# Target messages laid over the first layer's intermediate, and packed PSUM banks in the edge stage

## The diff under test

`msg_t` now lies in the same HBM as `h1`. Rows that are read before they are written hold old values of `h1`, which are finite. Only the rest behind `h1` is filled with zeros, in the set-up. In the edge stage the four chunks of a group, of 384 columns each, lie end to end in three PSUM banks of 512 columns, where each chunk had a bank of its own; matmuls that would cross a bank are cut there. The rectified target side `ftr` moves from two buffers in SBUF to one in the two freed banks.

```diff
@@ -114,6 +114,8 @@
         longer, early, due = sb("longer", [P, EP // P]), sb("early", [P, GROUPS - CG]), sb("due", [P, GROUPS // CG - 1])
         ends = sb("ends", [P, 2, GROUPS], i32)
         node, node_lo, node_hi = (sb(x, [P, GROUPS], i32) for x in ("node", "node_lo", "node_hi"))
+        blank = sb("blank", [RUN, (EP + RUN) * MSG_W // RUN - EP * D // RUN])
+        blank_ok, blank_out = sem("blank_ok"), sem("blank_out")
         falls, span, wide = sb("falls", [P, EP // P]), sb("span", [P, GROUPS]), sb("wide", [P, GROUPS])
         bad, bad2, bad_all = (sb(x, [P, 1]) for x in ("bad", "bad2", "bad_all"))
         w_in, k_in, o_in, zeroed, split, rowf_ok, rowf_out, made, chain, checked, bad_ok, bad_all_ok = (
...
@@ -132,6 +134,9 @@
                 sp.dma_start(m.cols[:, :], d.cols).then_inc(w_in, 16)
                 sp.dma_start(m.w2t[:, :], d.w2t).then_inc(w_in, 16)
                 sp.wait_ge(w_in, 48)
+                sp.wait_ge(blank_ok, 1)
+                sp.dma_start(d.rest, blank[:, :]).then_inc(blank_out, 16)
+                sp.wait_ge(blank_out, 16)
 
             @block.gpsimd
             def _(g):
...
@@ -139,6 +144,7 @@
                        allow_small_or_imprecise_dtypes=True)
                 g.iota(m.iota_p[:, :], [[0, 1]], base=0, channel_multiplier=1,
                        allow_small_or_imprecise_dtypes=True).then_inc(made, 1)
+                g.memset(blank[:, :], 0.0).then_inc(blank_ok, 1)
                 g.memset(m.ones[:, :], 1.0)
                 for t in (m.ident, m.before, m.after):
                     g.memset(t[:, :], 0.0).then_inc(zeroed, 1)
...
@@ -983,7 +989,6 @@
     ctx, sb, pb, sem = scope(nc, "thirdo")
     R = 4
     LAG_UP, LAG_PART = 2, 3
-    BLANK_ROWS = EP // P // (CG * 7)
     with ctx:
         h1 = [sb(f"h1{p}", [P, GE]) for p in range(R)]
         hr = [sb(f"hr{p}", [P, GE]) for p in range(R)]
...
@@ -992,7 +997,6 @@
         low = [sb(f"low{p}", [P, P]) for p in range(R)]
         high = [sb(f"high{p}", [P, NB]) for p in range(R)]
         part = [sb(f"part{q}", [P, WIN]) for q in range(2)]
-        blank = sb("blank", [P, BLANK_ROWS, MSG_W])
         sums = sb("sums", [P, NP_])
         ps = [pb(f"ps{p}", [P, CG, D]) for p in range(R)]
         ps_n = pb("ps_n", [P, NB])
...
@@ -1001,7 +1005,6 @@
         (relued, mm, up_ok, onehot, counted, summed, part_ok, taken, zeroed, deg_ok, turned, kept, passed) = (
             sem(x) for x in ("relued", "mm", "up_ok", "onehot", "counted", "summed", "part_ok", "taken", "zeroed",
                              "deg_ok", "turned", "kept", "passed"))
-        blank_ok, blank_out = sem("blank_ok"), sem("blank_out")
 
         def started(n, lag):
             return not (isinstance(n, int) and n <= lag)
...
@@ -1023,11 +1026,9 @@
                         sp.wait_ge(relued, n - R)
                     sp.dma_start(h1[p][:, :], d.h1[:, ds(i * (R * GE) + p * GE, GE)]).then_inc(h1_in[p], 16)
                 groups(sp, body)
-                sp.wait_ge(blank_out, 16 * CG * 7)
 
             @block.gpsimd
             def _(g):
-                g.memset(blank[:, :, :], 0.0).then_inc(blank_ok, 1)
                 for p in range(R):
                     g.memset(ohw[p][:, :, :], 0.0).then_inc(zeroed, 1)
                 g.memset(sums[:, :], 0.0).then_inc(zeroed, 1)
...
@@ -1088,10 +1089,6 @@
                                          scale=m.scale1[:, 0:1]).then_inc(relued, 1)
                     if started(n, LAG_PART):
                         bring((p - LAG_PART) % R, n - LAG_PART)
-                act.wait_ge(blank_ok, 1)
-                rows_of = d.msg_of[1][0:EP, :].rearrange("(p j r) f -> p j r f", p=P, r=BLANK_ROWS)
-                for j in range(CG * 7):
-                    act.dma_start(rows_of[:, j, :, :], blank[:, :, :]).then_inc(blank_out, 16)
                 groups(act, body)
                 for n in range(GROUPS - LAG_PART + 1, GROUPS + 1):
                     bring((n - 1) % R, n)
...
@@ -1565,7 +1562,6 @@
         pick = [sb(f"pick{p}", [P, GE]) for p in range(R)]
         rows = [sb(f"rows{p}", [P, CG, TN_W]) for p in range(R)]
         fs = [sb(f"fs{p}", [P, CG, 2 * D]) for p in range(2)]
-        ftr = [sb(f"ftr{p}", [P, CG, 2 * D]) for p in range(2)]
         prod = sb("prod", [P, CG, 2 * D])
         msg = [[sb(f"msg{w}{p}", [P, CG, MSG_W]) for p in range(R)] for w in range(2)]
         to = [sb(f"to{p}", [P, CG], i32) for p in range(R)]
...
@@ -1575,7 +1571,8 @@
         off, score, under, weight = sb("off", [P, RUN]), *(sb(x, [P, RUN, HEADS]) for x in ("score", "under", "weight"))
         most, top, fall, corr, wsum, den = (sb(x, [P, HEADS]) for x in ("most", "top", "fall", "corr", "wsum", "den"))
         part, old = sb("part", [P, D]), sb("old", [P, D])
-        ps = [pb(f"ps{p}", [P, CG, BANK]) for p in range(2)]
+        ps = [pb(f"ps{p}", [P, CG, 3 * D]) for p in range(2)]
+        ftr = pb("ftr", [P, CG, 2 * D])
         (w_in, picked, mm, added, sv_ok, joined, tv_ok, prod_ok, msg_ok, passed, passed_sp, zero_ok,
          zero_out) = (
             sem(x) for x in ("w_in", "picked", "mm", "added", "sv_ok", "joined", "tv_ok", "prod_ok",
...
@@ -1679,13 +1676,26 @@
             def _(pe):
                 pe.wait_ge(w_in, 32)
 
+                per_bank = BANK // D
+
+                def opens(c, part):
+
+                    return (c * 3 + part) % per_bank == 0
+
+                def in_banks(c, a, b):
+
+                    cut = [x for x in range(a + 1, b) if opens(c, x)]
+                    return zip([a] + cut, cut + [b])
+
                 def join(p, n):
 
                     pe.wait_ge(picked, n)
                     pe.wait_ge(sv_ok, n)
                     for c in range(CG):
-                        last = nc.tensor.matmul(ps[p % 2][:, c, 0:3 * D], pick[p][:, c * P:(c + 1) * P], win[p][:, :],
-                                                start=False, stop=True, skip_group_check=True)
+                        for a, b in in_banks(c, 0, 3):
+                            last = nc.tensor.matmul(ps[p % 2][:, c, a * D:b * D], pick[p][:, c * P:(c + 1) * P],
+                                                    win[p][:, a * D:b * D], start=False, stop=True,
+                                                    skip_group_check=True)
                     last.then_inc(joined, 1)
 
                 def body(i):
...
@@ -1696,9 +1706,11 @@
                             pe.wait_ge(tv_ok, n - 2)
                         for c in range(CG):
                             nc.tensor.matmul(ps[p % 2][:, c, 0:D], ft[p][:, c * P:(c + 1) * P], wt[:, :],
-                                             start=True, stop=False, skip_group_check=True)
-                            last = nc.tensor.matmul(ps[p % 2][:, c, D:3 * D], fe[p][:, c * P:(c + 1) * P], we[:, :],
-                                                    start=False, stop=False, skip_group_check=True)
+                                             start=opens(c, 0), stop=False, skip_group_check=True)
+                            for a, b in in_banks(c, 1, 3):
+                                last = nc.tensor.matmul(ps[p % 2][:, c, a * D:b * D], fe[p][:, c * P:(c + 1) * P],
+                                                        we[:, (a - 1) * D:(b - 1) * D], start=opens(c, a), stop=False,
+                                                        skip_group_check=True)
                         last.then_inc(mm, 1)
                         if not (first(i) and p == 0):
                             join((p - 1) % R, n - 1)
...
@@ -1769,7 +1781,7 @@
 
                     v.wait_ge(added, n)
                     v.wait_ge(tv_ok, n)
-                    step(v, nc.vector.scalar_tensor_tensor(prod[:, :, :], fs[p % 2][:, :, :], 0.0, ftr[p % 2][:, :, :],
+                    step(v, nc.vector.scalar_tensor_tensor(prod[:, :, :], fs[p % 2][:, :, :], 0.0, ftr[:, :, :],
                                                            ALU.max, ALU.mult), prod_ok, n)
                     for w in range(2):
                         nc.vector.tensor_reduce(msg[w][p][:, :, D:MSG_W],
...
@@ -1840,10 +1852,10 @@
                         if p == 1 and not (isinstance(i, int) and i < LATE):
                             run_weights(i - LATE + 1)
                         act.wait_ge(joined, n)
-                        if not (first(i) and p < 2):
-                            act.wait_ge(prod_ok, n - 2)
+                        if not (first(i) and p == 0):
+                            act.wait_ge(prod_ok, n - 1)
                         for half in range(2):
-                            nc.scalar.activation(ftr[p % 2][:, :, half * D:(half + 1) * D],
+                            nc.scalar.activation(ftr[:, :, half * D:(half + 1) * D],
                                                  ps[p % 2][:, :, (1 - half) * D:(2 - half) * D],
                                                  ACT.Relu)
                         if not first(i):
...
@@ -2524,8 +2536,11 @@
```

(7 more changed lines are left out.)

## The computation

```python
# layer 0: edge MLP with batch norms, summed by target
h = concat([x[src], x[dst]]) @ W1.T + b1
h = relu(batchnorm(h, g1, be1))
h = h @ W2.T + b2
x_out = segment_sum(relu(batchnorm(h, g2, be2)), dst)
# layer 1: attention over edges in both directions and self loops
q = relu(concat([x[node_i], stf]) @ Wq + bq)          # 2 heads of 64
k = relu(concat([x[node_j], ef, et]) @ Wk + bk)
v = concat([x[node_j], ef, et]) @ Wv + bv
scores = segment_softmax(sum(q * k) * SCALE, node_i)
out_emb = segment_sum(scores * v, node_i)
h = relu(concat([out_emb, x]) @ W1 + b1) @ W2 + b2
```

## Baseline

| | before |
| --- | --- |
| time, median of three runs | 4809.94 us (4796.91 to 4814.52) |
| profiled execution, its time | 4810.19 us |
| its span | 4808.5 us |
| TensorE busy | 3759.1 us (78%) |
| VectorE busy | 3251.0 us (68%) |
| GpSimd busy | 2780.3 us (58%) |
| ScalarE busy | 1443.4 us (30%) |
| mean granted TensorE clock | 0.794 |
| HBM read, written | 772.44 MB, 231.75 MB |

### Its profile

One profiled execution on the slowest core, in us unless ns is written; L12 is line 12 of the kernel. 1 busy time (PEld: TensorE's weight loads), 2 busy tenths in 40 slices (PEclk: granted clock), 3 DMA queues, 4 the chain that ended last, 5 costly groups with the idle time before them and its releaser, 6 DMA issues. The chain is left out here.

```text
span 4808.5 us, 71423 instructions
## 1 busy us (share of the span) xinstructions
PE 3759.1 (78%) x14335; PEld 2370.2 (49%) x14335; DVE 3251.0 (68%) x7860; ACT 1443.4 (30%) x2607; POOL 2780.3 (58%) x2708
## 2 busy tenths in 40 slices
PE   4877777787819996688787878887778888857995
PEld 2666555563319994344444444444444444423443
DVE  4777777776716775456666666666666666668996
ACT  1666666665504443211111111111111111110001
POOL 1777777771001113677777777777777777761110
PEclk8777888878959998777777777777777777768997
DMA  5777777776694443677777776777777777757773
GB/s 159 190 192 189 194 192 191 192 194 249 215 425 154 131 131 118 180 209 209 223 207 224 207 226 206 230 217 213 220 210 222 210 226 209 223 179 293 303 302 98
DMA packets 542275, 1005.03 MB, mean 209 GB/s; under 512 B 132753, under 2 KB 336786, under 8 KB 525586
## 3 DMA queue, kind: packets, MB, share of 16 engines
q0 software_dynamic: 115040, 475.92, 31.3%
q1 hardware_dynamic: 344690, 361.70, 27.5%
q10 hardware_dynamic: 82496, 166.91, 9.3%
HBM read 772.44 MB, written 231.75 MB: 209 GB/s over the span
## 5 line engine op out<-in xcount | busy, mean ns | idle before, releaser
L1632 POOL DMA_INDIRECT edgeso_rows<-tn,edgeso_idx x784 | 892.1, 1138 | 247.2 <-issue 238.1
L1639 POOL DMA_INDIRECT msg_s<-edgeso_msg,edgeso_to x784 | 878.2, 1120 | 246.3 <-issue 238.2
L679 POOL DMA_INDIRECT firsto_gs<-ta,firsto_idx x784 | 769.3, 981 | 308.4 <-issue 223.4
L1698 PE MATMUL edgeso_ps<-edgeso_wt,edgeso_ft 64*128 64x128 f32 x1568 | 496.3, 407 | 418.4 <-ACT edgeso_msg L1851 399.0
L1700 PE MATMUL edgeso_ps<-edgeso_we,edgeso_fe 128*128 128x256 f32 x1568 | 773.8, 587 | 0.0
L1687 PE MATMUL edgeso_ps<-edgeso_win,edgeso_pick 128*128 128x384 f32 x1568 | 739.2, 630 | 40.6 <-DVE edgeso_msg L1797 40.5
L1698 PEld LDWEIGHTS edgeso_ps<-edgeso_wt,edgeso_ft 64*128 64x128 f32 x1568 | 310.3, 246 | 831.8 <-issue 722.3
L1846 ACT ACTIVATE edgeso_ftr<-edgeso_ps 128x512 f32<-128x512 f32 x392 | 212.7, 595 | 1463.6 <-PE edgeso_ps L1687 1463.1
L1795 DVE TENSOR_TENSOR edgeso_fs<-edgeso_ps,edgeso_rows 128x1024 f32<-128x1024 f32 x196 | 239.3, 1221 | 527.5 <-DMA edgeso_rows<-tn,edgeso_idx 473.3
L1687 PEld LDWEIGHTS edgeso_ps<-edgeso_win,edgeso_pick 128*128 128x128 f32 x1568 | 411.8, 264 | 331.4 <-issue 232.6
L719 PEld LDWEIGHTS firsto_ps<-ident,firsto_gs 128*128 128x128 f32 x1568 | 259.2, 244 | 366.7 <-DMA firsto_gs<-ta,firsto_idx 330.2
(11 more groups left out here) (262 smaller groups left out, 6039.9 us busy)
## 6 DMA issues: line engine op xcount, KB each, us to landing
msg_t<-thirdo_blank ACTq DMA_DIRECT2D x28, 1820.0 KB
msg_t<-edgeso_msg ACTq DMA_DIRECT2D x196, 260.0 KB, 2.4
firsto_keyrow<-rowf SPq DMA_DIRECT2D x196, 256.0 KB
h<-firsto_h ACTq DMA_DIRECT2D x196, 256.0 KB
second_h<-h SPq DMA_DIRECT2D x98, 512.0 KB, 4.8
thirdo_h<-h SPq DMA_DIRECT2D x196, 256.0 KB, 2.7
edgeso_fe<-in_fe SPq DMA_DIRECT2D x196, 256.0 KB
edgeso_win<-tn SPq DMA_DIRECT2D x196, 192.0 KB
```

Source lines behind the costliest of these rows:

```text
L679: g.indirect_dma_start(gs[k][:, c, :], None, d.ta, bass.IndirectOffsetOnAxis(ap=idx[k][:, c:c + 1], axis=0)).then_inc(got[k], 16)
L1632: g.indirect_dma_start(rows[p][:, c, :], None, d.tn, bass.IndirectOffsetOnAxis(ap=idx[p][:, c:c + 1], axis=0)).then_inc(got[p], 16)
L1639: g.indirect_dma_start(d.msg_of[0], bass.IndirectOffsetOnAxis(ap=to[p][:, c:c + 1], axis=0), msg[0][p][:, c, :], None).then_inc(put[p], 16)
L1698: nc.tensor.matmul(ps[p % 2][:, c, 0:D], ft[p][:, c * P:(c + 1) * P], wt[:, :], start=True, stop=False, skip_group_check=True)
```

## A guess before measuring

The prediction took full DMA engines to bound the third stage's start and GpSimd's gathers the second layer's edge stage. It summed 4810 - 104 (zeros) + 3 (set-up) + 10 (cuts) = about 4,719 us, range 4,675 to 4,790.

## Timing with the edit

Run time went down by 3.3%.

| | before | changed |
| --- | --- | --- |
| time, median of four runs each | 4805.97 us (4796.91 to 4814.52) | 4645.89 us (4643.07 to 4655.17) |
| ratio | | 0.9671, 95% interval 0.9646 to 0.9695 |
| span of the profiled execution | 4808.5 us | 4646.6 us |
| third pass of the first layer | 527.0 us | 425.7 us |
| edge stage of the second layer | 2378.0 us | 2313.1 us |

A stage runs here from the first to the last instruction on its tiles. Two stages moved: the third pass by -101.3 us, the edge stage by -64.8 us. All others together grew by about 4 us.

The account below looks back on a forecast made before the run.

Parts of the forecast that it names:

- The zeros over the target messages: Start of the first layer's third stage: dropping 28 DMAs of 1,820 KB, which fill the DMA engines, gives back about 104 us.
- a set-up that grows by less than 3 us: Set-up: the remaining 0.8 MB of zeros go out beside 25 us of other work, for 0 to 3 us.
- The three cut matmuls a group: Second layer's edge stage: 0.05 to 0.1 us each, 0.2 us a group, mostly inside the slack: 0 to 40 us.
- TensorE's slack: Second layer's edge stage: TensorE follows GpSimd, waiting about 2 us a group for ScalarE, only 36.6 us in all for VectorE.
- The single target buffer: Second layer's edge stage: the one target buffer is free about 1.5 us before it is wanted.
- The strongest rival: Edge stage: cuts cost 0.68 us each, 2 us a group, and the kernel ends near 5,100 us; slower had 0.12.
- The pace of the edge stage: Second layer's edge stage: GpSimd sets it, 672 gathers of 1,146 ns, 0.3 us of issue ahead of each, no engine waits.

## Afterwards

### Why the prediction was wrong

The main cause of the measured outcome is two gains in two stages: 101 us from leaving out the zeros, which was foreseen, and about 50 us from moving one operand out of SBUF, which was not.

The zeros over the target messages. The prediction said that 28 stores of 1,820 KB keep ScalarE and the DMA engines busy at the start of the first layer's third pass, and that 104 us would come back. The pass went from 527.0 to 425.7 us, 101.3 us, and the kernel before with the shared memory alone took 4705.0 us in place of 4806.0, 101 us less. The mechanism and the size were right, and so was a set-up that grows by less than 3 us (it ends at 25.3 us in place of 24.9).

The three cut matmuls a group. They were expected to cost 0.05 to 0.1 us each, mostly inside TensorE's slack, 0 to 40 us in all, and 10 us stood in the sum. With the packed banks and the cuts, but the target side in SBUF, the kernel took 4698.2 us (4688 to 4710), without them 4705.0 us (4704 to 4717). No cost can be seen, and TensorE's busy time in the edge stage did not rise (1832 us with the cuts, 1835 without). The single target buffer cost nothing either, as had been said: in all 196 groups it was free before the join with the target's window ended. The strongest rival, cuts at 0.68 us each and a time near 5,100 us, did not come about. That price was taken from matmuls of the same stage that alternate between 64 and 128 rows of weights; the third pass, nine matmuls in 2.0 us, was the better row to read. Why the former take longer is not shown.

The pace of the edge stage: this is the step that failed. The prediction said that GpSimd sets the pace, with gathers of 1,146 ns and a gap of 0.3 us ahead of each. That was right. But it took the 1,146 ns as fixed, asked only whether TensorE would fall behind, and so forecast 0 to +40 us where the stage went from 2378.0 to 2313.1 us. An indirect DMA instruction of GpSimd, here called an issue, takes 0.97 us when no VectorE instruction runs beside it. In the kernel before, 148 of the 189 issues that began during VectorE's product of the two sides of the attention took over 1.2 us, as they ended only 0.8 to 0.9 us after the product. With the target side in PSUM none did, and the mean gather fell from 1,138 to 1,094 ns. With that one tile put back into SBUF the kernel took 4698.2 us in place of 4645.9. With the tile left in PSUM, but the product reading its SBUF operand twice, it took 4691.4 us. With the shared memory alone the stage took 2366.6 us and its gathers 1,122 ns. So the cause is that the product's second read from SBUF held GpSimd, and no longer does; it is not the place that ScalarE writes to, not the banks, and not where the messages lie in HBM. Without this gain the kernel would have ended inside the forecast range of 4,675 to 4,790 us; leaving out the zeros was enough to make it faster, as forecast.

The Trainium skill, page "SBUF — State Buffer", section "Who interferes with whom", states that a VectorE instruction with two SBUF inputs contends with a GpSimd instruction that reads SBUF, and that one with at most one SBUF input, outside the 2-port modes, does not. The traces here agree for the product: with one input from SBUF 0 of the 188 issues that began during it took over 1.2 us, with two 112 to 148 of some 190. The same section says that `tensor_tensor` was not seen to stall a DMA; for these indirect DMAs the measurement decides otherwise, as an issue of 2.76 us beside a `tensor_tensor` with both inputs in SBUF shows. One VectorE instruction with a single tensor from SBUF holds issues as well, the mask of 0.49 us that picks each edge's row of the window: 61 of 134 that began during it took over 1.01 us in the changed kernel. Whether it runs in a 2-port mode is not shown here.

Why not more than 50 us: the products had held GpSimd for 84 to 98 us, but 36 us come back while VectorE weighs the target messages that are read back, which still reads two tensors from SBUF: the time over 970 ns in issues that start there rose from 149 us, with the target side in SBUF, to 185. The small rest between the packed kernel with the target side in SBUF and the unpacked one, 7 us, lies inside the scatter of the runs, and whether it is a gain stays open.

### What to carry to other kernels

Where GpSimd issues indirect DMAs back to back, compare the mean of one issue with its length beside no VectorE work (here 1.14 against 0.97 us). If it is above, list the VectorE instructions during which long issues start, and give those with two SBUF operands one from PSUM if banks are free. Expect part of the gain back as a hold by the next such instruction. Packing accumulators over bank borders to free such banks cost nothing measurable here, where GpSimd set the pace. A fill that only keeps stale memory finite can be replaced by memory that already holds finite values.

### What the runs showed of the hardware

A VectorE reduction does not hold GpSimd's issues: issues of the changed kernel that mostly overlap the reductions that follow the product take 966 ns on average, and those that mostly overlap the multiplication by the weights, with two SBUF operands, 1,965 ns. Those that mostly overlap an addition of one PSUM and one SBUF operand take 998 ns for one addition and 970 for the other; every one over 1.01 us among the former had begun during the mask that runs just before it. A held issue ends 0.81 to 0.88 us after the instruction that holds it, nearly a whole issue of 0.97 us, whether that instruction is the product (with both operands in SBUF), the weighing and adding of target messages, or the mask. In the four kernels whose product reads two tensors from SBUF, issues that began within the last 0.1 us before it were not held; they took at most 1.0 us.

In the packed kernels, which have one target buffer, ScalarE's table load (1.28 us, in one group of four) moved off TensorE's path. Before, it started when the join with the target's window ended; ScalarE's timeline of the kernel before:

```profile
...
3019.02 1.28 ACT L1846 ACT_TABLE_LOAD   x1 [7.55 <-PE edgeso_ps L1687]
...
3020.32 1.08 ACT L1846 ACTIVATE edgeso_ftr<-edgeso_ps 128x512 f32<-128x512 f32 x2
...
```

In the changed kernel it starts when the product of the group before ends, and is over ahead of the join:

```profile
...
3026.92 1.28 ACT L1858 ACT_TABLE_LOAD   x1 [4.64 <-DVE edgeso_prod L1784]
3029.29 0.58 ACT L1858 ACTIVATE edgeso_ftr<-edgeso_ps 128x512 f32<-128x512 f32 x1 [1.09 <-PE edgeso_ps L1696]
...
```

TensorE's wait for ScalarE fell by 62 us, from 398.9 to 336.5 us, between the kernel with the shared memory alone and the packed one with the target side in SBUF; 46 loads of 1.28 us are 59 us. But its wait for VectorE rose by 54, and the kernel's time moved by 7 us, inside the scatter: here, time given to an engine that follows was handed on as another wait.
